# Embedding tower on one core: the three scanned tables start one tile later, and the second layer is split around the sums in tiles 1, 2, 3 and 6

### What is the reference?

```python
e = jnp.stack([tbl_0[ids[:, 0]], ..., tbl_31[ids[:, 31]]], axis=1)   # 2048 x 32 x 64
s = jnp.sum(e, axis=-1)                                             # 2048 x 32
z = s[:, ROW] * s[:, COL]                                           # all 496 pairs i < j
h = jnp.concatenate([z, dense_ctx], axis=1)                         # 2048 x 512
h = jnp.maximum(h @ W_top1 + b_top1, 0.0)                           # 512 units
h = jnp.maximum(h @ W_top2 + b_top2, 0.0)                           # 256 units
y = h @ W_top3                                                      # 2048 x 1
```

### What was edited?

The schedule of scanned tables per tile goes from 0, 1, 2, 3, 3, 3, 3, 3 to 0, 0, 1, 2, 3, 3, 3, 3, so the gathers go from 108 to 114. Their loads, sums and one-hots move one tile later. `LATE` goes from tiles 0, 1, 2 to tiles 1, 2, 3, 6, with VectorE's and TensorE's lists rewritten to suit; the one-hot packs that ScalarE builds ahead are still built during tiles 0, 1 and 2. The rows of block numbers that TensorE needs for the first one-hots are loaded by single DMAs spread over two queues and ahead of more of the table loads, with a semaphore for each half; the storing of block numbers moves behind them. In tile 0 the picks and lookups are placed earlier among the pack sums. The hunks left out adapt helpers: a semaphore array, the two helpers that issue the loads and stores, and the waits on counts of scanned one-hots.

```diff
@@ -24,12 +24,13 @@
 SCANS = 3
 SCANNED = [GATHERED[NG - 1 - s] for s in range(SCANS)]
-SCANNED_IN = [0, 1, 2, 3, 3, 3, 3, 3]
+SCANNED_IN = [0, 0, 1, 2, 3, 3, 3, 3]
 SCAN_ROWS = 33
 SCAN_PIECES = 3
 SCAN_PADDED = SCAN_PIECES * P * SCAN_ROWS
-LATE = (0, 1, 2)
+LATE = (1, 2, 3, 6)
 PACKS, STRIPS = 6, 4
 SLOTS = PACKS * STRIPS
@@ -97,6 +98,16 @@
 LOOK_AT = order_of_looks()
+def scan_onehots(t):
+    return SCAN_PIECES * sum(SCANNED_IN[u] > 0 for u in range(t + 1))
+def scan_arrivals(t):
+    return 16 * sum(SCANNED_IN[u] > 0 for u in range(t % 2, t + 1, 2))
 def gather_arrivals(t, g):
...
@@ -360,51 +367,49 @@
             sp.dma_start(index[:, :, :], ids_rows).then_inc(index_in, 16)
             load_pack(0)
             load_pack(1)
+            sp.wait_ge(parts_found, 3)
+            for part in range(DISTANCE_ROWS):
+                load_block_row(sp, 0, 0, part)
+            sp.wait_ge(blocks_found, 1)
+            store_numbers(sp, row_dram, row_small, 0, rows_stored)
+            store_numbers(sp, row_dram, row_small, 1, rows_stored)
             load_pack(2)
-            sp.wait_ge(parts_found, 3)
-            load_block_rows(sp, 0)
             load_pack(3)
-            sp.wait_ge(blocks_found, 1)
-            store_numbers(sp, row_dram, row_small, rows_stored)
+            sp.wait_ge(rows_stored, 32)
+            load_rows(0)
             load_pack(4)
             load_pack(5)
-            sp.wait_ge(rows_stored, 32)
-            load_rows(0)
             sp.dma_start(ones_sb[:, :], ones.bitcast(bf16)).then_inc(const_in, 16)
             load_dense(0)
             load_rows(1)
             sp.dma_start(W1_sb[:, :, :], W1.rearrange("(k p) n -> p k n", p=P)).then_inc(first_weights_in, 16)
             sp.wait_ge(tables_split, 1)
             load_scanned(0, 0)
-            load_scanned(0, 1)
             sp.dma_start(W2_sb[:, :, :], W2.rearrange("(k p) n -> p k n", p=P)).then_inc(second_weights_in, 16)
-            sp.wait_ge(scan_stored, 16)
-            load_scan_numbers(1)
-            sp.wait_ge(tables_split, 2)
-            load_scanned(0, 2)
-            sp.dma_start(W3_sb[:, :], W3.broadcast_to([P, H2])).then_inc(third_weights_in, 16)
-            load_dense(1)
             sp.wait_ge(row_picked, LOOK_AT[0, 2] + 1)
             load_rows(2)
+            sp.wait_ge(scan_stored, 16)
             load_scan_numbers(2)
+            load_scanned(0, 1)
+            load_dense(1)
+            sp.dma_start(W3_sb[:, :], W3.broadcast_to([P, H2])).then_inc(third_weights_in, 16)
             sp.wait_ge(tables_split, LOOKS)
+            load_scanned(0, 2)
+            load_scan_numbers(3)
             for k in range(SCAN_PIECES):
                 load_scanned(1, k)
             for t in range(TILES - 1):
                 if t + 3 < TILES:
                     sp.wait_ge(row_picked, LOOK_AT[t + 1, 2] + 1)
                     load_rows(t + 3)
-                if t + 2 < SCANS:
-                    for k in range(2):
-                        sp.wait_ge(scan_summed, SCAN_PIECES * t + k + 1)
-                        load_scanned(t + 2, k)
-                if t + 3 < TILES:
-                    sp.wait_ge(scan_onehot_built, SCAN_PIECES * (t + 1))
+                if t and t + 3 < TILES:
+                    sp.wait_ge(scan_onehot_built, scan_onehots(t + 1))
                     sp.wait_ge(row_picked, LOOK_AT[t + 1, LOOKS + scan_looks(t + 1) - 1] + 1)
                     load_scan_numbers(t + 3)
-                if t + 2 < SCANS:
-                    sp.wait_ge(scan_summed, SCAN_PIECES * (t + 1))
-                    load_scanned(t + 2, SCAN_PIECES - 1)
+                if 1 <= t < SCANS - 1:
+                    for k in range(SCAN_PIECES):
+                        sp.wait_ge(scan_summed, SCAN_PIECES * (t - 1) + k + 1)
+                        load_scanned(t + 1, k)
                 if t == 1:
                     sp.wait_ge(blocks_stored, 32)
                 if t in (1, 2):
@@ -485,33 +490,40 @@
             act.dma_start(b1_sb[:, :], b1).then_inc(first_bias_in, 16)
             act.wait_ge(ids_in, 16)
             act.activation(distance[:, 1, 0, 0:1], one_of_p, ACT.Square).then_inc(distances_found, 1)
-            act.wait_ge(blocks_found, 2)
-            store_numbers(act, block_dram, block_small, blocks_stored)
-            load_block_rows(act, 1)
+            act.wait_ge(parts_found, 3)
+            for part in range(DISTANCE_ROWS):
+                load_block_row(act, 0, 1, part)
             for q in range(PACKS):
                 onehot_pack(0, q)
-            act.wait_ge(blocks_found, 4)
-            act.dma_start(scan_dram.rearrange("s t n -> s (t n)").rearrange("s (p x) -> p s x", p=P),
-                          scan_small[:, :, :]).then_inc(scan_stored, 16)
+                load_block_row(act, 1, q // DISTANCE_ROWS, q % DISTANCE_ROWS)
             for n in range(PACKS, PACKS_TO[0]):
                 onehot_pack(n // PACKS, n % PACKS)
+                if n == PACKS:
+                    act.wait_ge(blocks_found, 4)
+                    act.dma_start(scan_dram.rearrange("s t n -> s (t n)").rearrange("s (p x) -> p s x", p=P),
+                                  scan_small[:, :, :]).then_inc(scan_stored, 16)
             act.wait_ge(distances_in_psum, 2 * PACKS)
-            load_block_rows(act, 2)
+            for half in range(2):
+                for part in range(DISTANCE_ROWS):
+                    load_block_row(act, 2, half, part)
+            for half in range(2):
+                store_numbers(act, block_dram, block_small, half, blocks_stored)
             copy_sums(0)
             copy_right(0, 0)
             copy_right(0, 1)
             act.wait_ge(first_bias_in, 16)
             for t in range(TILES):
                 prepare = t + 1 < TILES
-                if t in LATE:
+                stream = t + 1 < len(PACKS_TO)
+                if stream:
                     ahead = [(n // PACKS, n % PACKS) for n in range(PACKS_TO[t], PACKS_TO[t + 1])]
                 else:
                     ahead = [(t + 2, q) for q in range(DVE_PACKS[t + 2], PACKS)] if t + 2 < TILES else []
-                first = 2 if t in LATE else 1
+                first = 2 if stream else 1
                 for u, q in ahead[0:first]:
                     onehot_pack(u, q)
                 first_units(t, 0)
-                for u, q in ahead[first:] if t in LATE else ahead[1:2]:
+                for u, q in ahead[first:] if stream else ahead[1:2]:
                     onehot_pack(u, q)
                 if prepare and t not in LATE:
                     copy_sums(t + 1)
...
@@ -681,11 +693,11 @@
             sum_pack(2)
             sum_pack(3)
             split_packs(1)
+            pick_rows(0, 0)
             sum_pack(4)
+            pick_rows(0, 1)
             sum_pack(5)
             split_packs(2)
-            pick_rows(0, 0)
-            pick_rows(0, 1)
             pick_rows(0, 2)
             sum_gathered(0)
             split_gathered(0)
@@ -703,50 +715,61 @@
             for t in range(TILES - 1):
                 ahead = t + 2 < TILES
+                table = t - 1
                 if t in LATE:
-                    sum_scanned(t, 0)
-                    sum_scanned(t, 1)
+                    if t - 1 not in LATE:
+                        if t == 1:
+                            dve.wait_ge(third_weights_in, 16)
+                        weigh_tile(t - 1)
+                    if table < SCANS:
+                        sum_scanned(table, 1)
                     pick_rows(t + 1, 2)
-                    if t == 0:
-                        build_scan_onehot(1)
-                        sum_gathered(1)
-                        split_gathered(1)
-                    sum_scanned(t, 2)
-                    split_scanned(t)
-                    if t:
+                    if table < SCANS:
+                        sum_scanned(table, 2)
+                        split_scanned(table)
                         sum_gathered(t + 1)
                         split_gathered(t + 1)
                     for j in range(scan_looks(t + 1)):
                         pick_scan_rows(t + 1, j)
-                    if t == 0:
-                        dve.wait_ge(third_weights_in, 16)
-                    build_scan_onehot(t + 2)
-                    if t + 3 >= MEASURED:
-                        build_onehot(t + 3)
+                    if table >= SCANS:
+                        sum_gathered(t + 1)
+                        split_gathered(t + 1)
+                    if ahead:
+                        build_scan_onehot(t + 2)
+                        if t + 2 >= MEASURED:
+                            build_onehot(t + 2)
+                    if table + 1 < SCANS:
+                        sum_scanned(table + 1, 0)
                     multiply_pairs(t + 1, 0)
-                    pick_rows(t + 2, 0)
+                    if ahead:
+                        pick_rows(t + 2, 0)
                     weigh_tile(t)
                     multiply_pairs(t + 1, 1)
```

(58 more changed lines are left out.)

### What does the profiler show before the change?

The page is one execution under the profiler, slowest core; times in us unless marked ns, Lnnn a source line. Parts: engine busy times, 40 slices in busy tenths (PEclk is TensorE's granted clock), DMA queues, the critical chain, the costliest instruction groups (busy, mean ns, idle before and its releaser), DMA issues.

```text
span 176.4 us, 2505 instructions
## 1 busy us (share of the span) xinstructions
PE 139.7 (79%) x912; PEld 101.3 (57%) x912; DVE 115.6 (66%) x229; ACT 77.7 (44%) x106; POOL 112.0 (64%) x112
## 2 busy tenths in 40 slices
PE   0000566388991998988899889999999999999994
PEld 0000111155561765666568648787877878788883
DVE  4997299945897249993999865459638827543101
ACT  2100699521581023912296263557739655114120
POOL 2777777777777777777777877778779774000000
PEclk9999999999998799999999999999999999999999
DMA  5999999999999997337212542415510111000000
GB/s 192 416 338 218 350 347 268 282 346 330 279 350 347 397 342 249 120 113 270 57 23 73 159 154 64 122 34 160 191 29 15 27 33 22 0 4 0 0 0 2
DMA packets 12731, 29.64 MB, mean 168 GB/s; under 512 B 3824, under 2 KB 8048, under 8 KB 10928
## 3 DMA queue, kind: packets, MB, share of 16 engines
q1 hardware_dynamic: 7776, 25.37, 43.3%
q0 software_dynamic: 3456, 3.55, 8.6%
q10 hardware_dynamic: 1488, 0.58, 1.6%
HBM read 29.13 MB, written 0.13 MB: 166 GB/s over the span
## 4 chain that ended last, share of the span: by engine, by line
PE 55%; DVE 18%; DMA 18%; SPq 4%; issue 3%; ACT 1%; DVEq 0%
PE ps_others L874 14%; PE ps_h1b L856 12%; PE ps_h1a L856 11%; DMA rows<-in_tbl 11%; DMA rows<-in_small_tables 6%; DVE scan_sums L622 6%; PE ps_look L808 3%; PE ps_pairs L844 3%; PE ps_others L825 3%; PE ps_look L773 3%; DVE picked L570 2%; SPq L311 2%; SPq L353 2%; DMA number_and_count<-in_ids_slots 2%; DVE sums L664 1%
## 5 line engine op out<-in xcount | busy, mean ns | idle before, releaser
L435 POOL DMA_INDIRECT gathered<-in_tbl,index x108 | 111.8, 1035 | 35.6 <-issue 32.0
L856 PE MATMUL ps_h1a<-z,W_sb 128*128 128x256 f32 x128 | 33.3, 403 | 2.0 <-DVE z L616 1.4
L856 PE MATMUL ps_h1b<-z,W_sb 128*128 128x256 f32 x128 | 31.1, 387 | 0.0
L874 PE MATMUL ps_others<-W_sb,h 128*128 128x256 f32 x120 | 29.6, 391 | 0.0
L856 PEld LDWEIGHTS ps_h1a<-z,W_sb 128*128 128x128 f32 x128 | 24.3, 198 | 8.0 <-issue 3.9
L453 ACT ACTIVATE onehot<-ps_pairs,number_and_count 128x1024 bf16<-128x1024 f32 x15 | 16.9, 1126 | 25.0 <-PE ps_pairs L794 25.0
L856 PEld LDWEIGHTS ps_h1b<-z,W_sb 128*128 128x128 f32 x128 | 23.2, 190 | 4.5 <-issue 1.9
L874 PEld LDWEIGHTS ps_others<-W_sb,h 128*128 128x128 f32 x120 | 22.6, 198 | 3.0
L794 PE MATMUL ps_pairs<-block_rows,distance_sb 3*128 3x256 bf16 x60 | 7.6, 341 | 20.0 <-DMA block_rows<-block_parts 18.4
L570 DVE SCALAR_TENSOR_TENSOR picked<-row_all,number_and_count,ps_look 128x512 bf16<-128x512 uint8 x24 | 17.7, 742 | 8.6 <-PE ps_look L773 8.1
L622 DVE TENSOR_REDUCE scan_sums<-rows 128x33 f32<-128x2112 f32 x9 | 20.9, 2346 | 2.5 <-DMA rows<-in_tbl 2.5
(11 more groups left out here) (75 smaller groups left out, 148.7 us busy)
## 6 DMA issues: line engine op xcount, KB each, us to landing
rows<-in_tbl SPq DMA_DIRECT2D x9, 1056.0 KB, 17.3
rows<-in_small_tables SPq DMA_DIRECT2D x5, 1152.0 KB, 10.2
block_all<-block_dram SPq DMA_DIRECT2D x3, 768.0 KB, 5.2
scan_all<-scan_dram SPq DMA_DIRECT2D x5, 384.0 KB, 3.9
gathered<-in_tbl,index POOLq DMA_INDIRECT x108
row_all<-row_dram SPq DMA_DIRECT2D x8, 192.0 KB
W_sb<-in_W SPq DMA_DIRECT2D x1, 1024.0 KB, 16.4
rows<-in_small_tables SPq DMA_DIRECT2D x1, 832.0 KB, 14.1
```

What stands on the lines that cost most here:

```text
L435: pool.indirect_dma_start(gathered[:, b, n, :], None, tables[GATHERED[f]], bass.IndirectOffsetOnAxis(index[:, t * TILE_CHUNKS + c, f:f + 1 ...
L856: last = pe.matmul(ps_h1[n // 2][:, n % 2 * TB:(n % 2 + 1) * TB], W1_sb[:, k, n * P:(n + 1) * P], z[:, b, k, :], start=(k == 0), stop=(k = ...
L874: last = pe.matmul(out_units, h1[:, k, c * P:(c + 1) * P], W2_sb[:, k, :], start=False, stop=(k == KT - 1))
```

### What were the times without the change?

| what | before |
|---|---|
| median of three runs | 179.8 us |
| the profiled execution's own time | 178.18 us |
| its span | 176.4 us |
| PE busy | 139.7 us (79%) |
| DVE busy | 115.6 us (66%) |
| ACT busy | 77.7 us (44%) |
| POOL busy, gathers (108 of 1035 ns mean) | 111.8 us, with 35.6 us idle just before them, 32.0 of it "issue" |
| chain that ended last | PE 55%, DVE 18%, DMA 18% |

### Did it help?

Slower: a run takes 1.2% more time than it did.

| | before | after |
|---|---|---|
| median | 179.65 us (177.31 to 180.37, 4 runs) | 180.58 us (180.26 to 182.38, 4 runs) |
| ratio | | 1.0115, 95% interval 1.0063 to 1.0166 |
| profiled execution, its span | 178.18 us, 176.4 us | 180.26 us, 178.4 us |
| PE busy | 139.7 us | 138.9 us |
| POOL gathers | 108, 1035 ns mean | 114, 1018 ns mean |

The kernel became about 1% slower. The ratio stands for 2.1 us and the two profiled executions are 2.0 us apart, while the medians differ by only 0.9 us, since one run of the kernel before took 177.31 us and three took about 180.

What follows compares the result with a forecast made beforehand. Scanned tables' sums hold TensorE up in tiles 0 to 3, then TensorE is full, with GpSimd never resting. Last sums at 159.0 + 5.0 + 12.1 = 176.1 us span, against 176.4; predicted time 179.7 us, range 177.9 to 181.7.

Steps and rivals of the forecast that it cites:

- gathers 19 to 36 land near 51 us, so tile 1's first layer can start near 61 us: Tile 1: it waits only for these gathers, no longer for a scanned table, so its first layer starts near 61, not 66 us.
- the lower clock: Last tile: after idling 3 to 4 us for gathers TensorE is clocked lower, adding about 1.5 us (181.2 us); slower: 0.25.
- TensorE could reach the last tile's sums 3 to 5 us earlier, and idles for the gathers there.: Last tile's sums: TensorE arrives some 3 to 5 us earlier but cannot use it, idling 3 to 4 us for gathers.
- Here the new order pays: Tile 6 to the end: only half a layer stands between last sums and last tile's first layer; 5.0 us to its second quarter.
- GpSimd's rhythm: Whole kernel: six more gathers at 1.25 us each cost 7.5 us and move GpSimd's end from 147.9 to 155.4 us.
- The tail: From the last tile's sums to the end: 5.0 us to the first layer's second quarter, then 12.1 us.
- the landing of 1.8 us behind the end: Last gather: it lands 1.8 us after GpSimd's end at 155.4 us, ahead of 0.5 us of sums and 1.0 us of split.

### Why was the prediction wrong about the direction, and right about the engine only in the early tiles?

**The main cause.** The change made the gathers the pace of the early tiles, and of tile 1 first. With the first 12 of tile 0's gathers left out, which puts GpSimd 15 us ahead at tile 1 and 12 us at the end, the changed kernel took 172.46 us and not 180.58 (ratio to the kernel before 0.969, interval 0.961 to 0.977), while the kernel before stayed within about 1% under the same edit (177.15 to 178.56 us). So the new schedule could be worth about 3%, and the waits for gathers take that back. Of the 8.0 us between the spans of the changed kernel with and without them, 6.65 us are there when tile 1's first layer starts: 58.37 us with 12 fewer, 65.02 us in the changed kernel.

**The second cause.** The waits alone leave the change nearly at a draw; what makes it slower is the new order in tile 6. When that tile's first layer starts, the changed kernel is 0.35 us behind the one before (149.41 us against 149.06), and at the end 2.0 us. The other 1.65 us arise in between, 29.0 us against 27.3, where no sum waits for a gather. With 12 gathers fewer, tile 6 back in the old order brought the changed kernel from 172.46 to 170.73 us.

**What tile 1 traded.** Before, TensorE idled 3.55 us in tile 0 for the sums of the first scanned table. The change took the table away and gave tile 1 two gathers more, issued 1.25 us apart behind all others. The last is issued at 47.8 us and lands at 53.7; TensorE idles 3.42 us for it. One wait was changed for an equal one. The reverse shows it too: two more gathers in tile 1 (and four later ones) put into the kernel before raised its wait from 3.55 to 8.40 us and its ratio to 1.024 (interval 1.013 to 1.035).

**The step that failed first: "gathers 19 to 36 land near 51 us, so tile 1's first layer can start near 61 us".** The issue was right (47.8 us), the landing was not. I had no row for a landing and used 1.8 us behind the gather's end. At tile 1 it was 5.0 us behind the end and 5.9 us behind the start, while table loads kept the DMA engines fully busy (390 GB/s between 47.8 and 53.7 us). The trace of the kernel before could not show this, since none of its sums waited for a gather: tile 1's ran at 50.7 us, behind a gather issued at 45.25 us. From that wrong landing followed that tile 1 would gain 5 us; it gained 0.4.

**The second half of the same step: the lower clock was priced at the wrong place.** The prediction kept it as a risk for the end of the kernel, about 1.5 us. It came in tile 0: after the idle from 51.8 to 55.2 us the granted clock was 0.56 of full speed between 55.6 and 61 us (the mix of the two levels, 1.2 and 2.4 GHz), and eight matmuls of 1.99 us took 3.78. With 12 gathers fewer there was no such idle and the clock stayed at 1.00. The kernel before paid the same toll after its own wait (0.63 between 56.6 and 61 us), so it isn't what made the change slower, but it belongs to what the change could have saved. A shorter wait does not save it: with only 2 gathers fewer, and a wait of 0.98 us, the eight matmuls still took 3.43 us.

**"TensorE could reach the last tile's sums 3 to 5 us earlier, and idles for the gathers there."** It didn't. It was ahead by 2.7 us at tile 2 and by 3.0 us at tile 3 (second half of the first layer's first quarter, 101.80 us after against 104.81). Then it lost. Tile 3 ran in the new order and took over a table's sums: from there to the same point of tile 4 took 16.9 us, where the old kernel took 15.1 (119.03 + 0.87 - 104.81). The gathers have no part in this, for with 12 of them fewer it took 16.8 us. The sums of tile 5 waited for a gather issued at 119.24 us that landed 6.35 us later, beside loads of 768 and 192 KB issued at 119.79 and 121.16 us: TensorE idled 1.18 us. At tile 5 nothing of the lead was left (134.39 us against 134.04).

**"Here the new order pays": the step that gave the wrong direction.** The forecast was a sum: the last tile's sums complete at 159.0 us, held up by the gathers, then 5.0 us to the second quarter of the last tile's first layer, then 12.1 us to the end, 176.1 us in all. The last two terms measured 4.9 and 12.3 us. The first measured 161.2, and the gathers didn't set it. I took 17.1 us behind the sums against 19.4 before as a gain, and didn't ask what the order does to the moment of the sums. In the new order the scanned lookups of the last tile stand behind tile 6's whole first layer, so lookup, two picks, the gathers' sums and the split run one after another from 157.0 to 160.9 us. The sums came 4.2 us later than before (161.2 us against 157.0), of which 0.35 us were brought along; what follows them was 2.2 us shorter. So the order cost 3.85 us ahead of the sums and gave 2.2 us behind them, and its price is 1.65 us. TensorE idles 0.47 us for the copied sums and 0.70 us for the pair products there, and the kernel before idled for neither; the rest of the price was not taken apart. With tile 6 alone back in the old order the kernel took 179.35 us, ratio to before 1.0037 (interval 0.9998 to 1.0077), against 1.0115 for the whole change. By the spans the price is 0.8 us with the gathers in the way and 1.4 us without, and 1.7 us by the medians without.

**What held.** GpSimd's rhythm: the 114th gather ended at 154.0 us, against 155.4 forecast and 147.9 before. The tail: from the sums to the end 17.2 us, as against 17.1. And at the very end the landing of 1.8 us behind the end was fair too: there the last gather landed 1.5 us behind its end, 2.4 behind its start, in the run with the old order. By that the last gather of the changed kernel had landed at about 155.5 us, over 3 us before VectorE came to it. That the time forecast, 179.7 us, came near the 180.58 measured is luck: a wait for gathers that did not occur stood in the sum for a delay by TensorE's order that was not foreseen.

**How the skill reads here.** The Trainium skill, page "Perfetto Trace Analysis", section "DMA Instruction — SWDGE (GPSIMD)", says that the profiled end of such an instruction is the end of writing descriptors, and not of moving data. The trace agrees: the record of tile 1's last gather ends at 48.8 us, and its sum could start at 53.7. The Trainium skill, page "DMA: Bandwidth & Descriptors", section "Anatomy of one DMA — SWDGE (gpsimd) path", gives a fixed cost of about 2.0 us for each such DMA. The 2.4 us at the end of the kernel are near it; the 5.9 to 7.7 us beside bulk loads are three to four times that, and the measurement decides.

**What stays open.** Why a landing takes 6 us and more beside loads was not taken apart: that the loads in flight do it rests on where long and short landings lie, not on a run that moved a load. The loading of block rows by two queues and the lighter order in tile 0 weren't undone by themselves. Tile 0's first layer started at 40.95 us and at 41.22 before, and its second quarter at 44.89 us and at 46.34; then TensorE idled 1.27 us for a one-hot and 3.42 us for the gathers, so a gain by them is not shown.

### What carries over to other kernels?

Before work is moved from a table scan to gathers, ask when the last gather of the next tile lands, not how many there are: its issue time is the count times the pace, and the landing behind it was 2.4 us where the DMA engines were 12% busy and 5.9 to 7.7 us beside bulk loads. An engine with slack over the whole span can have none in the second tile. An order that shortens the path behind a point has to be priced with what it does to the path ahead of it.

### What did the hardware show that was not expected?

- The landing of a gather of 128 rows of 256 bytes differed threefold, and the long ones lie beside other loads: 2.4 us behind its issue at tiles 6 and 7 (measured with tile 6 in the old order, DMA engines 12% busy), 7.7 and 5.9 us for the two parts of tile 1 beside the table loads (100% busy), 6.9 us at tile 3 (75% busy), 6.35 us at tile 5 beside loads of 768 and 192 KB (60% busy), 7.2 us at tile 1 in the kernel before with six gathers more.
- A short wait was enough for slow matmuls: with 2 gathers fewer, idles of 1.27 and 0.98 us with 0.86 us of matmuls between them, and the next eight took 3.43 us and not 1.99. In the same run they took 3.27 us after a single idle of 1.97 us at tile 5. After a single idle of 1.27 us (12 gathers fewer) or of 1.18 us (tile 5 of the changed kernel) they took 1.99.
- The runs that have no such idle also agree better: the four of the changed kernel with 12 gathers fewer span 0.9 us, and four with tile 6 in the old order as well 1.3 us, with a granted clock of 1.00; eleven of the kernel before span 2.5 us (177.14 to 179.66) with 0.98 to 1.00.
- A gather's record grows from 0.94 us to 3.26 us when VectorE builds one-hots beside it (111.93 us; the one-hots ran from 111.58 to 114.37 us). The Trainium skill, page "SBUF — State Buffer", section "SBUF: two separate sides", states that of a GpSimd instruction and a VectorE instruction in a two-port mode the one that starts first holds a shared port for the whole instruction and the other is blocked. The trace fits: the gather's record ends 0.8 us behind the one-hots. It shows no modes, and beside VectorE's fp32 sums of 2.35 us (from 102.22 us) the records stayed at 0.94 to 0.95 us.
